# Last cross-attention: maxima's rows in another bank, score pieces two stages ahead, reciprocals at the end; film part reordered

### What does this kernel compute?

```python
# A, B (first cross-attention)
topv, topi = jax.lax.top_k(scores, 32); probs = softmax(topv)
c_t = (mean over heads of the scattered probs) @ V
scale_in, shift_in = split(c_t @ W_film_in + b_film_in)
x = layernorm(x_text) * (1 + mod_gate * scale_in) + mod_gate * shift_in
K = 2 * einsum('dn,dnl->dl', dC, exp(dtA * arange(L))).real   # L = 64, n = 64 states
y = irfft(rfft(x, 2L) * rfft(K, 2L))[:L] + x * D_skip
scale_out, shift_out = split(c_t @ W_film_out + b_film_out)
y = y * (1 + mod_gate * scale_out) + mod_gate * shift_out
# E (last cross-attention): 16 heads of 16, 64 queries, 1601 keys
scores = einsum('bhid,bhjd->bhij', q, k) * scale
attn = softmax(scores); out = einsum('bhij,bhjd->bhid', attn, v) @ Wo
```

### What was edited?

In E: the pieces are dealt over the slots so that some of a stage run two stages ahead; the rows of the maxima go to the second bank of a turned pair instead of bank 4; the sums of each stage have their own tile, their totals are copied out of PSUM by ScalarE, and VectorE computes the reciprocals after the loop; the low part of the second half's queries is made by GpSimd from copies of ScalarE in place of VectorE. In A and B: squares in place of five complex products, the gate's scaling of the film rows on ScalarE in place of GpSimd, the transform of the kernel in bank 0 in place of bank 5 and earlier in TensorE's order, and the two halves of the transform of x in the other order.

```diff
-        SLOT_M = [[4, 3, 3, 3, 3, 0, 0]] * 3 + [[0] * 7]
+        SLOT_M = [[4, 3, 3, 3, 3, 1, 1], [3, 3, 3, 3, 2, 1, 1], [3, 3, 3, 3, 2, 0, 0], [0] * 7]
+        def row_bank(s):
+            return 2 * (((s - 1) * NC2 + NC2 - 1) % 2) + 1 if s else 4
...
-                    if c2 == 0 and s >= 2:
-                        pe.wait_ge(S["E_o"], s - 1)
+                    if c2 == 0 and s >= 2:
+                        pe.wait_ge(S["E_acc"], 2 * (s - 1))
...
             def sums(s):
                 act.wait_ge(S["E_pv"], (s + 1) * NC2)
-                if s:
-                    act.wait_ge(S["E_o"], s)
-                cp(flat(e_sum[0:SUMS]), PS[0:SUMS, 6 + s % 2, 0:P]).then_inc(S["E_acc"], 1)
+                cp(flat(e_sum[s][0:SUMS]), PS[0:SUMS, 6 + s % 2, 0:P]).then_inc(S["E_acc"], 1)
+            def totals(s):
+                act.wait_ge(S["E_sums_psum"], s + 1)
+                cp(flat(e_tot[s][0:SUMS]), PS[0:SUMS, 6 + s % 2, D:D + P]).then_inc(S["E_acc"], 1)
+            def queries_exact(b):
+                act.wait_ge(S["E_q_psum"], 2)
+                for h in range(2):
+                    cp(q32[b][h][64:96, :]..., PS[64:96, QUERY_BANK[1], :]..., qscale[64:96, 2 * b + h:2 * b + h + 1])
...
-                    if s == 0 and c2 in (3, 4):
-                        queries_high(1, c2 - 3)
+                    if s == 0 and c2 in (1, 3):
+                        queries_exact(c2 // 2)
+                    if s == 0 and c2 in (2, 4):
+                        queries_high(1, c2 // 2 - 1)
+                    if s and c2 == 5:
+                        totals(s - 1)
...
                     if c2 == 4 and s + 1 < len(STAGES):
                         max_parts(s + 1)
-                        if s == 0:
-                            queries_low(*QUERIES[2])
-                            queries_low(*QUERIES[3])
-                    if s and c2 == 5:
-                        sums_out(s - 1)
-            sums_out(len(STAGES) - 1)
+            for s in range(len(STAGES)):
+                sums_out(s)
...  (GpSimd, stage E)
+            for b in range(B):
+                pool.wait_ge(S["E_qhi"], B + b + 1)
+                for h in range(2):
+                    o = eqz[b][64:96, 8 + h:16:2, :]
+                    i_ = g.tensor_tensor(o, q32[b][h][64:96, :]..., o, ALU.subtract)
+                i_.then_inc(S["E_q"], 1)
...  (TensorE, end of stage A)
             lag_products(1)
+            film_rows(pe, mm, 0)
             mean(2)
-            film_rows(pe, mm, 0)
+            kernel_dft(pe, mm, 0, 0, 4)
             mean(3)
             film_rows(pe, mm, 1)
             gather(1)
-            kernel_dft(pe, mm, 0, 0, 2)
+            kernel_dft(pe, mm, 0, 4, 6)
             gathered_turn(1)
-            kernel_dft(pe, mm, 0, 2, 4)
+            kernel_dft(pe, mm, 0, 6, LB)
             context_values()
-            kernel_dft(pe, mm, 0, 4, 6)
+            kernel_dft(pe, mm, 1, 0, 4)
...  (TensorE, stage B)
             film(0)
-            kernel_dft(pe, mm, 0, 6, LB)
-            kernel_dft(pe, mm, 1, 0, LB)
+            kernel_dft(pe, mm, 1, 4, LB)
             pe.wait_ge(S["xf"], 2)
-            for b in range(2):
+            for b in (1, 0):
+                if b == 0:
+                    pe.wait_ge(S["kfreq"], 1)
...  (ScalarE, stage A)
+            act.wait_ge(S["wB_in"], 16 * 3)
+            cp(films[:, :, 1, :], films[:, :, 1, :], gate[0:1, :])
+            nc.scalar.activation(films[:, :, 0, :], films[:, :, 0, :], ACT.Identity, bias=ones[0:1, 0:1],
+                                 scale=gate[0:1, :]).then_inc(S["made"], 1)
             lag_out(0)
+            lag_out(1)
             exps_rest(3)
-            lag_out(1)
...  (GpSimd, stage A)
+            def square(o, x):
+                tmp = [ctmp[:, i, 0] for i in range(3)]
+                g.tensor_tensor(tmp[0], x[0], x[0], ALU.mult)
+                g.tensor_tensor(tmp[1], x[1], x[1], ALU.mult)
+                own.step(g.tensor_tensor(tmp[2], x[0], x[1], ALU.mult))
+                g.tensor_tensor(o[0], tmp[0], tmp[1], ALU.subtract)
+                own.step(g.tensor_tensor(o[1], tmp[2], tmp[2], ALU.add))
-            cmul(wp[1], wp[0], wp[0])
+            square(wp[1], wp[0])
             cmul(part(coef, 1), part(coef, 0), wp[0])
-            cmul(wp[2], wp[1], wp[1])
+            square(wp[2], wp[1])
...
             prob(0)
-            cmul(part(big, 1), wp[2], wp[2])
+            square(part(big, 1), wp[2])
...
-            cmul(part(big, 2), part(big, 1), part(big, 1))
+            square(part(big, 2), part(big, 1))
             cmul(part(big, 3), part(big, 2), part(big, 1))
-            cmul(part(big, 4), part(big, 2), part(big, 2))
+            square(part(big, 4), part(big, 2))
...
-            g.tensor_scalar(films[:, :, 0, :], films[:, :, 0, :], gate[0:1, :], 1.0, ALU.mult, ALU.add)
-            g.tensor_scalar(films[:, :, 1, :], films[:, :, 1, :], gate[0:1, :], None, ALU.mult).then_inc(S["made"], 1)
-            pool.wait_ge(S["rowdiag"], UNITS)
             for n in range(2):
+                if n:
+                    pool.wait_ge(S["rowdiag"], UNITS)
                 pool.wait_ge(S["lag_raw"], n + 1)
```

More of the change, by code:

```diff
@@ L333, in perceiver @@
         emx, enm = [t.take(4, 4) for _ in range(2)], [t.take(3, 4) for _ in range(2)]
-        e_sum, e_rz = t.take(2, T), t.take(2, T)
+        e_sum, e_tot, e_rz = [t.take(2, T) for _ in range(4)], [t.take(2, T) for _ in range(3)], t.take(2, T)
+        q32 = ((work, flat(xnT)), (xn, CX[:].rearrange("p a b -> p (a b)")))
         e_out = [t.take(2, T) for _ in range(4)]
@@ L495, in kernel_dft @@
                 pe.wait_ge(S["kdft_in"], 16)
-                pe.wait_ge(S["meanT"], 4)
-            o = PS[:, 5, n * P:(n + 1) * P]
+                pe.wait_ge(S["lag_raw"], 1)
+            o = PS[:, 0, n * P:(n + 1) * P]
             for a in range(first_, last_):
@@ L505, in kfreq_out @@
             act.wait_ge(S["kfreq_psum"], 2)
-            cp(kfreq[:], PS[:, 5, 0:D]).then_inc(S["kfreq"], 1)
+            cp(kfreq[:], PS[:, 0, 0:D]).then_inc(S["kfreq"], 1)
         SCORE_BANK = (0, 4, 0, 0)
@@ L799, in act_A @@
             powers_turned(3)
+            act.wait_ge(S["wB_in"], 16 * 3)
+            films = rows[0:1, 0:1024].rearrange("p (f a d) -> p f a d", f=2, a=2)
+            cp(films[:, :, 1, :], films[:, :, 1, :], gate[0:1, :])
+            nc.scalar.activation(films[:, :, 0, :], films[:, :, 0, :], ACT.Identity, bias=ones[0:1, 0:1],
+                                 scale=gate[0:1, :]).then_inc(S["made"], 1)
             lag_out(0)
+            lag_out(1)
             exps_rest(3)
-            lag_out(1)
             mean_out(1)
@@ L1027, in pool_A @@
             prob(2)
-            pool.wait_ge(S["wB_in"], 16 * 3)
-            films = rows[0:1, 0:1024].rearrange("p (f a d) -> p f a d", f=2, a=2)
-            g.tensor_scalar(films[:, :, 0, :], films[:, :, 0, :], gate[0:1, :], 1.0, ALU.mult, ALU.add)
-            g.tensor_scalar(films[:, :, 1, :], films[:, :, 1, :], gate[0:1, :], None, ALU.mult).then_inc(S["made"], 1)
-            pool.wait_ge(S["rowdiag"], UNITS)
             for n in range(2):
+                if n:
+                    pool.wait_ge(S["rowdiag"], UNITS)
                 pool.wait_ge(S["lag_raw"], n + 1)
@@ L1073, in pe_B @@
             o = PS[:, 1, 0:D]
-            for b in range(2):
-                pe.wait_ge(S["B_yf"], b + 1)
+            for n, b in enumerate((1, 0)):
+                pe.wait_ge(S["B_yf"], n + 1)
                 for f in range(2):
-                    i_ = mm(o, wB["idft"][:, b, f, :], prd[:, b, f, :], start=b == 0 and f == 0, stop=b == 1 and f == 1)
+                    i_ = mm(o, wB["idft"][:, b, f, :], prd[:, b, f, :], start=n == 0 and f == 0, stop=n == 1 and f == 1)
             i_.then_inc(S["B_y_psum"], 1)
@@ L1137, in dve_B @@
             dve.wait_ge(S["kfreq"], 1)
-            for b in range(2):
-                dve.wait_ge(S["B_dft_psum"], b + 1)
+            for n, b in enumerate((1, 0)):
+                dve.wait_ge(S["B_dft_psum"], n + 1)
                 v.tensor_tensor(prd[:, b], PS[:, 2 * b, :].rearrange("p (f d) -> p f d", f=2),
@@ L1475, in maxima_rows @@
                 for p in range(PAIRS):
-                    i_ = mm(PS[0:KR, 4, p * P:(p + 1) * P], emax[s % 2][:, p, :], ident16[:], start=True, stop=True)
+                    i_ = mm(PS[0:KR, row_bank(s), p * P:(p + 1) * P], emax[s % 2][:, p, :], ident16[:], start=True, stop=True)
                 i_.then_inc(S["E_mrow_psum"], 1)
@@ L1531, in sum_rows @@
             def sum_rows(s):
-                pe.wait_ge(S["E_acc"], s + 1)
-                mm(PS[:, 6 + s % 2, D:D + P], wE["fold"][0:SUMS, :], flat(e_sum[0:SUMS]), start=True, stop=True
+                pe.wait_ge(S["E_acc"], 2 * s + 1)
+                mm(PS[:, 6 + s % 2, D:D + P], wE["fold"][0:SUMS, :], flat(e_sum[s][0:SUMS]), start=True, stop=True
                    ).then_inc(S["E_sums_psum"], 1)
@@ L1618, in maxima_rows_out @@
```

(30 more changed lines are left out.)

### Where does the old version spend its time?

One profiled execution on the slowest core, in us unless ns is written; L12 is line 12 of the kernel. 1 busy time (PEld: TensorE's weight loads), 2 busy tenths in 40 slices (PEclk: granted clock), 3 DMA queues, 4 the chain that ended last, 5 costly groups with the idle time before them and its releaser, 6 DMA issues.

```text
span 279.1 us, 6735 instructions; the slowest of 8 cores (276.2 to 279.1 us)
## 1 busy us (share of the span) xinstructions
PE 255.1 (91%) x2863; PEld 186.5 (67%) x2863; DVE 170.1 (61%) x351; ACT 123.6 (44%) x241; POOL 84.1 (30%) x142
## 2 busy tenths in 40 slices
PE   8699999899799989999999989989999989988992
PEld 8444545476577758867898756566667759767781
DVE  3879999999990250535274368989783231593103
ACT  4256277496641046345210231675567501484040
POOL 2779999999943010300000400000000000060001
PEclk9999999999999999999999999999999999999799
DMA  7999910001996977996310698200000044000000
GB/s 144 230 224 232 350 36 2 1 0 29 203 276 205 204 141 164 215 292 286 68 49 2 180 317 220 31 2 6 2 5 4 5 143 160 2 0 2 0 0 19
DMA packets 12137, 31.07 MB, mean 111 GB/s; under 512 B 3749, under 2 KB 7849, under 8 KB 10955
## 3 DMA queue, kind: packets, MB, share of 16 engines
q1 hardware_dynamic: 11812, 30.37, 42.0%
q10 hardware_dynamic: 296, 0.28, 0.5%
HBM read 25.38 MB, written 0.13 MB: 91 GB/s over the span
## 4 chain that ended last, share of the span: by engine, by line
PE 55%; DVE 16%; POOL 12%; issue 7%; ACT 6%; DMA 2%; POOLq 0%; ACTq 0%; DVEq 0%
PE PS L1519 5%; PE PS L1467 4%; PE PS L2069 4%; PE PS L2070 4%; DVE keys_region L1677 3%; PE PS L1495 3%; ACT keys_region L353 3%; PE PS L584 2%; DMA z_region<-in_ssm 2%; PE PS L477 2%; PE PS L475 2%; PE PS L1810 2%; PE PS L599 2%; PE PS L499 2%; PE PS L1324 1%
## 5 line engine op out<-in xcount | busy, mean ns | idle before, releaser
L385 POOL TENSOR_TENSOR bn<-bn,mhalf 128x1 f32<-128x1 f32 x10 | 6.0, 602 | 133.2 <-DVE bn L367 133.2
L353 ACT ACTIVATE z_region<-PS 128x256 f32<-128x256 f32 (+11 forms) x40 | 22.6, 605 | 40.7 <-PE PS L394 19.7
L1627 ACT ACTIVATE keys_region<-PS 124x1024 f32<-124x1024 f32 (+1 forms) x28 | 26.5, 963 | 16.4 <-PE PS L1495 16.0
L353 ACT ACTIVATE keys_region<-PS 128x400 bf16<-128x400 f32 (+8 forms) x48 | 21.3, 482 | 17.6 <-PE PS L426 10.2
L890 DVE MATCH_REPLACE8 z_region<-z_region 128x1601 f32<-128x1601 f32 x16 | 29.0, 1811 | 0.0
L1677 DVE TENSOR_REDUCE keys_region<-PS 128x1 f32<-128x401 f32 x48 | 25.6, 571 | 4.7 <-PE PS L1467 4.5
L887 DVE MAX8 z_region<-z_region 128x8 f32<-128x1601 f32 x15 | 27.4, 1827 | 0.4
L353 ACT ACTIVATE values_region<-PS 124x256 f32<-124x256 f32 (+2 forms) x28 | 11.9, 428 | 31.7 <-PE PS L477 29.6
L1467 PE MATMUL PS<-z_region,keys_region 97*64 97x401 bf16 x128 | 20.9, 350 | 2.5 <-DVE keys_region L1683 0.9
L1495 PE MATMUL PS<-keys_region,z_region 100*64 100x128 bf16 (+2 forms) x416 | 19.2, 220 | 0.8 <-ACT keys_region L353 0.7
L1495 PEld LDWEIGHTS PS<-keys_region,z_region 100*64 100x64 bf16 (+2 forms) x416 | 15.3, 109 | 4.3 <-ACT keys_region L353 1.5
(11 more groups left out here) (336 smaller groups left out, 516.9 us busy)
## 6 DMA issues: line engine op xcount, KB each, us to landing
z_region<-keys_region SPq DMA_DIRECT2D x24, 200.1 KB, 5.0
w_region<-in_wF SPq DMA_DIRECT2D x1, 3072.0 KB, 12.5
w_region<-in_wD SPq DMA_DIRECT2D x1, 2304.0 KB, 17.3
values_region<-in_wG SPq DMA_DIRECT2D x1, 2048.0 KB, 10.0
z_region<-in_ctx SPq DMA_DIRECT2D x2, 1008.0 KB
w_region<-in_wB SPq DMA_DIRECT2D x1, 1792.0 KB
w_region<-in_wD SPq DMA_DIRECT2D x1, 1704.0 KB, 12.7
w_region<-in_wB SPq DMA_DIRECT2D x1, 1664.0 KB, 9.0
```

The costliest lines, as they stand in the source:

```text
L353: return nc.scalar.activation(o, i, ACT.Copy, scale=scale)
L1627: nc.scalar.activation(eP[g % RING][0:r, 0:n, :], PS[0:r, 2 * (g % 2):2 * (g % 2) + n, :], ACT.Exp).then_inc(S["E_p"], 1)
```

### How long did it take before?

| | us |
|---|---|
| median of 3 runs | 280.67 (279.48 to 281.34) |
| profiled execution | 280.93 |
| its span on the slowest core, and on all cores | 279.1 (276.2 to 279.1) |
| busy PE / DVE / ACT / POOL | 255.1 / 170.1 / 123.6 / 84.1 |

### What was expected?

GpSimd was taken to lead the first cross-attention until 43 us, with TensorE nearly full to the film part's end, and VectorE to bound three-piece slots in the last. 280.7 - 0.9 - 1.0 = 278.8 us, range 277.0 to 280.6.

### What happened to the run time?

The edit hardly moved the run time (-0.37%).

The changed kernel took 280.41 us (median of 20 runs, 279.13 to 281.96); the kernel before, run beside it, 281.38 us. The ratio is 0.9963 with a 95% interval of 0.9945 to 0.9982: faster by 0.37%, about 1.0 us (0.0037 x 281.4), where 1.9 us were forecast.

The account below looks back on a forecast made before the run.

Parts of the forecast that it names:

- First cross-attention, 0.9 us forecast: First cross-attention: GpSimd leads until 43 us; two shortened squarings end its first subtraction some 0.8 us earlier; 0.9 us counted.
- That only reorders TensorE's work: Film part: the kernel's transform moves from behind the film product to before it, said only to reorder TensorE's work.
- the unshortened top-k of VectorE: First cross-attention: VectorE's top-k, not shortened, could swallow the first gain; part of the way to 281.7 us, no separate chance.
- Last cross-attention, 1.0 us forecast: Last cross-attention: fewer pieces in some slots and reciprocals off VectorE's busy part, less ScalarE's added copies; 1.0 us counted.
- the fifth slot with two pieces: Last cross-attention: the fifth slot, 2.42 us with the sums' product, should lose about 0.45 us in each of two stages.
- the first slots: Last cross-attention: the first slots, with three pieces instead of four, lose perhaps 0.1 us.
- A slot with three pieces: Last cross-attention: maxima of a piece take 0.571 us on VectorE, so such a slot is VectorE-bound at about 1.9 us.
- The copies of ScalarE there, 0.1 us forecast: Last cross-attention, last stage: the copies added to ScalarE may cost 0.1 us.
- cost next to nothing: Last cross-attention: two pieces filled in where TensorE waited 0.60 us for the maxima cost next to nothing.
- The way to the other side: Top-k swallows the first gain and a piece waits about 1 us for GpSimd's queries: 281.7 us; slower by over 1%: 0.07.

Follow-up runs that it names:

- last part alone: The kernel before with only the part of the change in the last cross-attention; ratio of times 1.0008 (0.9970 to 1.0045), mean span +0.33 us.
- the collision alone: The kernel before plus two GpSimd subtractions, results unread, run over VectorE's parts of the second stage's maxima; TensorE's wait 1.34 us, first to second rows 13.15 us.

### Why was the prediction wrong?

The direction was right and the size was not: 1.9 us forecast, about 1.0 measured. The change in the first cross-attention gave what was forecast; the change in the last cross-attention gave nothing, because work that it moved to GpSimd held up VectorE on the path that TensorE waits for. (A mean span is the time from a core's first to its last instruction, averaged over cores and executions; brackets hold 95% intervals.)

- **First cross-attention, 0.9 us forecast: held.** With the changes to the first cross-attention and the film part alone the mean span was 1.17 us under that of the kernel before (0.81 to 1.55). The step was that two squarings ahead of GpSimd's first long subtraction lose a product each, and that the subtraction so ends some 0.8 us earlier. In the trace GpSimd's chain to it is 0.94 us shorter, 0.92 of it in the two squares (2.15 us each in place of 2.61), though its products take 0.40 to 0.46 us and not all 0.46. TensorE's first product that depends on it comes 0.84 us earlier on the mean of all traces, 1.05 us in the two of this comparison. No run had the squares alone. "That only reorders TensorE's work" held too: from that product to the inverse transform it is 53.72 us where it was 53.84. The fear that the unshortened top-k of VectorE would swallow the gain did not come true.
- **A gain that nobody counted.** In the kernel before, TensorE waited up to 1.55 us for ScalarE's copy ahead of that product, and on one core of eight, after 1.43 us, the granted clock fell to the lower level and the way to the inverse transform took 55.35 us. In three kernels with the old first part this happened on 3 of 24 cores, 0.19 us on their mean; in five with the new one, where the wait was at most 1.03 us, on none of 40. The forecast has no such term: as far as the 1.17 us holds it, which is likely and not shown, that is luck.
- **Last cross-attention, 1.0 us forecast: failed.** The changes to it alone left the mean span 0.33 us above that of the kernel before (-0.03 to +0.67). A stage here runs from one product that makes the rows of the maxima to the next, in seven slots; into these the pieces are dealt, the score products that VectorE takes the maxima of. The pieces dealt anew did shorten the second stage, 12.14 us in place of 12.78, and the third, 12.30 in place of 12.90, and those added to the first stage cost it nothing. The sum of the two, 1.24 us, is near what was counted, but its terms were mis-sized and offset each other: the fifth slot with two pieces lost 0.30 us in each (2.42 to 2.12) where 0.45 were forecast, and the way to the third slot lost 0.38 and 0.18 us where perhaps 0.1 was forecast for the first slots; the last two slots make up the rest. A slot with three pieces was read as bound by VectorE at 1.9 us; its three reductions take 1.61 us, and in each such slot VectorE waits 0.29 us for TensorE.
- **The copies of ScalarE there, 0.1 us forecast: 0.17 us measured.** From the fourth rows to the last output product it is 13.06 us in place of 12.71, 0.35 us more. The copy of the sums' totals, ahead of the copy that TensorE waits for, costs 0.17 us of it, and 0.13 us are only the row product coming earlier. Taken together the pieces and the copies leave 0.64 + 0.60 - 0.35 = 0.89 us, and with GpSimd's subtraction started after VectorE's parts of the maxima the way from the first rows to the last output product did take 49.9 us in place of 50.8.
- **The step that failed** is a term that the sum held at nothing: what the low part of the queries does to VectorE once GpSimd makes it. The forecast took TensorE's wait of 0.60 us for the maxima as given, and said only that pieces filled into it "cost next to nothing". But GpSimd's second pair of subtractions landed on the six short VectorE instructions that the wait is for: two of them took 0.66 and 0.61 us in place of 0.17 and 0.18, and the wait became 1.36 us, the first stage 13.33 us in place of 12.41. That is 0.92 us, as much as the pieces gain. This is the main cause: with that pair alone delayed until VectorE is done, the wait was 0.43 us and the mean span 2.06 us under that of the kernel before (1.64 to 2.48); with two such subtractions added to the kernel before, and nothing else, its wait went from 0.60 to 1.34 us. The Trainium skill, page "SBUF — State Buffer", section "SBUF: two separate sides", says that VectorE and GpSimd share one pair of ports and that whoever has it keeps it for a whole instruction, where VectorE's side reads two operands from SBUF or runs in a two-port mode. The trace agrees: both were held to within 0.05 us of the end of GpSimd's instruction, while reductions out of PSUM kept their 0.57 us beside the same subtractions. One of the two is a subtraction of two SBUF operands, the other a cast of one; in which mode the cast ran no run shows.
- **A second cost, not foreseen:** after the longer wait the granted clock fell on five of eight cores (0.72 on the mean of the 6 us behind it), and the second stage took 13.43 to 13.68 us in place of 12.14. With products on constants put into the wait no core's clock fell. How much of this reaches the whole time was not separated.
- **The way to the other side** that was named, a piece waiting for GpSimd's part of the queries, did not happen. GpSimd's work did harm at another engine than the one that waits for its result.

### What carries over to other kernels?

When work goes to an idle GpSimd, look at what VectorE does in the same microsecond, not only at who waits for the result: a long GpSimd instruction on SBUF can turn a chain of 0.2 us VectorE instructions into one of 0.6 us each. If that chain is what TensorE waits for, let GpSimd's work wait for its end; here one semaphore wait brought the gain from about 1.0 us of time to 2.06 us of mean span. And a copy added in front of the one that starts the next stage costs time there, here 0.17 us for a copy of 0.27 us, however idle its engine is on average.

### What did the runs show of the hardware?

- VectorE's cast of 4 float32 elements a row to bf16 and its subtraction of two SBUF operands were held by GpSimd's `tensor_tensor` until about its end (0.50 to 0.67 us in place of 0.17 to 0.18); a reduction with one float32 SBUF operand that started together with GpSimd's instruction (0.17 us) and reductions out of PSUM (0.57 us) were not.
- After TensorE waits of 1.34 to 1.37 us for the maxima the clock fell on some cores: on 5 of 8 in the changed kernel, 3 of 8 with its last part alone, 1 of 8 with the collision alone in the kernel before; after waits of 0.43 and 0.60 us on none. In the first cross-attention it fell after waits of 1.41, 1.43 and 1.65 us, and did not after 1.39 and 1.55 us on other cores. Each of these falls cost 1.0 to 1.5 us. What decides on which core it falls stays open.
